# Turning softmax probabilities with VectorE block transposes and a swap through HBM instead of TensorE transposes

## The diff under test

The exponentials stay in PSUM, written over the scores. VectorE transposes them there in blocks of 32 x 32 into blkT in SBUF, four instructions a pair. A 32 x 32 block transpose turns each block but leaves it on its group of 32 partitions, so the four groups still have to be swapped: SyncE stores blkT to a buffer in HBM (852 KB, two such buffers) and reads it back with four transfers, one for each group of 32 partitions, into blkP (one buffer). ScalarE copies blkP as the high part into probsT and GpSimd subtracts to get the low part (before: VectorE); probsT now has two buffers. The next load of blkP waits until GpSimd has read it. Scores of pair g+2 are computed ahead of the product of pair g, and the queries of pair g+3 are formed inside it. Score chunks are 384, 384, 384 and 450 columns wide (before: 400, 400, 400 and 402). GpSimd's split of the next context is cut into pieces that follow its subtractions in the steps 1 to 6 of a batch, and the context transposes move one pair earlier. Some weight transposes of the next stage move into the last step.

```diff
-    CW = (SL - 1) // NC
+    CW = 3 * P
...
-    CT_STEP = NT - 2
+    CT_STEP = NT - 3
...
-    probs = sb("probs", [P, 2, SL])
-    probsT = sb("probsT", [P, 2, NJ, P], F32R)
+    blkP = sb("blkP", [P, Q, NJ, 32])
+    probsT = sb("probsT", [P, 2, 2, NJ, P], F32R)
...
+    spill = [nc.dram_tensor(f"spill{n}", [P, Q * NJ * 32], F32, kind="Internal").ap() for n in range(2)]
...
+            def step(b, t, first, last):
+                g = b * NT + t
+                sp.wait_ge(blk_ready, g + 1)
+                if not (first and t < 2):
+                    sp.wait_ge(p_loaded[t % 2], (b * (NT // 2) + t // 2) * 16 * Q)
+                sp.dma_start(spill[t % 2], blkT[:].rearrange("p c j i -> p (c j i)")).then_inc(blk_stored, 16)
+                if not (first and t == 0):
+                    sp.wait_ge(p_ready, g)
+                sp.wait_ge(blk_stored, 16 * g + 16)
+                for c in range(Q):
+                    sp.dma_start(blkP[32 * c:32 * c + 32, :, :, :].rearrange("p a j i -> p a (j i)"),
+                                 spill[t % 2].rearrange("(a k) (c n) -> c k a n", a=Q, c=Q)[c]).then_inc(p_loaded[t % 2], 16)
...
+            def p_low(b, t):
+                pool.wait_ge(p_hi, b * NT + t + 1)
+                pool.tensor_tensor(probsT[:, t % 2, 1, :, :].rearrange("p j (a i) -> p a j i", a=Q), blkP[:],
+                                   probsT[:, t % 2, 0, :, :].rearrange("p j (a i) -> p a j i", a=Q).bitcast(F32),
+                                   ALU.subtract).then_inc(p_ready, 1)
...
-            def t_hi(b, t, i, last):
...
+            def p_high(b, t, first):
+                act.wait_ge(p_loaded[t % 2], (b * (NT // 2) + t // 2 + 1) * 16 * Q)
+                if not (first and t < 2):
+                    act.wait_ge(av_filled, b * NT + t - 1)
+                act.activation(probsT[:, t % 2, 0, :, :].rearrange("p j (a i) -> p a j i", a=Q), blkP[:], ACT.Copy
+                               ).then_inc(p_hi, 1)
...
+            def blocks(g):
+                dve.wait_ge(exp_first, g + 1)
+                if not (isinstance(g, int) and g == 0):
+                    dve.wait_ge(blk_stored, 16 * g)
+                for n in range(NC - 1):
+                    dve.transpose(blkT[:, :, 3 * n:3 * n + 3, :].rearrange("p c j i -> p j c i"),
+                                  ps[:, SC + n, 0:CW].rearrange("p (j c k) -> p j c k", c=Q, k=32))
+                dve.wait_ge(exp_done, g + 1)
+                dve.transpose(blkT[:, :, JA:NJ, :].rearrange("p c j i -> p j c i"),
+                              ps[:, SC + NC - 1, :].rearrange("p (j c k) -> p j c k", c=Q, k=32)).then_inc(blk_ready, 1)
...
             def step(b, t, first, last):
...
+                if more:
+                    pe.wait_ge(blk_ready, g + 2)
+                    pe.wait_ge(qp_ready, g + 3)
+                    for n in range(NC):
...
                         scores_chunk(n)
...
+                        if n == 1 + spread and before:
+                            o_transposes(g - 1)
+                    if before:
+                        by_wv(pt, g - 1)
...
                 pe.wait_ge(ctx_ready, b + 1)
+                pe.wait_ge(p_ready, g + 1)
                 for j in range(NJ):
...
-                    pe.matmul(ps[:, ACC, :], probsT[0:r, 0, j, :],
+                    pe.matmul(ps[:, acc_bank(t, last), :], probsT[0:r, t % 2, 0, j, :],
```

More of the change, by code:

```diff
@@ L40, in perceiver_layer @@
     NC = 4
-    CW = (SL - 1) // NC
+    CW = 3 * P
     CL = (NC - 1) * CW
-    SLP = NC * CW + 2
+    SLP = SL + 1
+    Q = P // 32
+    JA = CL // P
     HID = w_gate.shape[0]
@@ L46, in perceiver_layer @@
     SCALE = float(DH) ** -0.5
-    assert NC * CW + 1 == SL and CW % 2 == 0 and SQ == DH and 0 < JR < P and NT == 8
-    GROUPS = [(0, 4), (4, 8), (8, 12), (12, NJ)]
+    assert CL < SL < CL + 512 and SLP % 2 == 0 and SQ == DH and 0 < JR < P and NT == 8 and NJ - JA == Q
     CTG = [(0, 2), (2, 4), (4, 6), (6, 8), (8, 10), (10, 11), (11, 12), (12, NJ)]
-    NG, NCT = len(GROUPS), len(CTG)
-    RING = NT * NG + NCT
-    CT_STEP = NT - 2
+    NCT = len(CTG)
+    CT_STEP = NT - 3
     CT_AT = (0, 1, 5, 8, 11)
     CT_EARLY = len(CT_AT)
-    CT_NEED = [next(i for i, c in enumerate(CTG) if c[1] * P >= min((n + 1) * CW + 2 * (n == NC - 1), JF * P + 1)) + 1
+    CT_NEED = [next(i for i, c in enumerate(CTG) if c[1] * P >= (n + 1) * CW or c[1] == NJ) + 1 if n < NC - 1 else NCT
                for n in range(NC)]
@@ L86, in perceiver_layer @@
     rowsum = sb("rowsum", [P, 2])
-    rinv = sb("rinv", [P, 2])
+    rinv = sb("rinv", [P, 4])
     warm = sb("warm", [P, 8])
@@ L94, in perceiver_layer @@
     xnT = sb("xnT", [P, 2, KD, TOK], F32R)
+    blkT = sb("blkT", [P, Q, NJ, 32], at=xn_at)
+    tail_at = place[0] - 4 * KD * TOK
+    o_lo = sb("o_lo", [P, D], at=tail_at)
+    o_sb = sb("o_sb", [P, D], at=tail_at + 4 * D)
+    oT = sb("oT", [P, KD, P], at=tail_at + 8 * D)
+    bo_row = sb("bo_row", [P, D], at=tail_at + 12 * D)
     heads_at = place[0]
@@ L117, in perceiver_layer @@
     ctxs = sb("ctxs", [P, 2, NJ, 2, D], F32R)
+    qp = sb("qp", [P, 2, KD, P], F32R)
     assert place[0] <= nc.sbuf_usable_end, place[0]
@@ L186, in perceiver_layer @@
         ring_filled, ring_hi, ring_freed = sem("ring_filled"), sem("ring_hi"), sem("ring_freed")
-        scores_filled, row_max, neg_max, exp_done, sum_done, rinv_ready = (
-            sem("scores_filled"), sem("row_max"), sem("neg_max"), sem("exp_done"), sem("sum_done"), sem("rinv_ready"))
+        scores_filled, row_max, neg_max, exp_first, exp_done, sum_done, rinv_ready = (
+            sem("scores_filled"), sem("row_max"), sem("neg_max"), sem("exp_first"), sem("exp_done"), sem("sum_done"), sem("rinv_ready"))
+        blk_ready, blk_stored, p_loaded = sem("blk_ready"), sem("blk_stored"), [sem(f"p_loaded{n}") for n in range(2)]
+        p_hi, p_ready = sem("p_hi"), sem("p_ready")
         av_filled, olo_ready, o_ready = sem("av_filled"), sem("olo_ready"), sem("o_ready")
@@ L206, in perceiver_layer @@
         WT_N = 16 + 9
+        WT_EARLY = 3
         FFN_N = 2 * NM
@@ L245, in ct_base, with after, acc_bank @@
         def ct_base(b):
-            return 0 if isinstance(b, int) and b == 0 else b * RING - NG
-        def t_base(b, t, last):
-            return NCT + b * RING + t * NG + (NCT if t > CT_STEP and not last else 0)
+            return b * NCT
+        def after(b, t, n):
+            return (b, t + n) if t + n < NT else (b + 1, t + n - NT)
+        def acc_bank(t, last):
+            return TP if last and t == NT - 2 else ACC
         def ring_bank(n):
@@ L294, in _, with load_nat @@
             load_raw(1)
[L295 to L303, removed]
+            def load_nat(n, w):
                 sp.dma_start(nat[n][:], w.rearrange("h p d -> (h p) d").rearrange("(r p) d -> p r d", p=P)
                              ).then_inc(nat_loaded, 16)
+            def step(b, t, first, last):
[10 more added lines that the diff above has]
+                                 spill[t % 2].rearrange("(a k) (c n) -> c k a n", a=Q, c=Q)[c]).then_inc(p_loaded[t % 2], 16)
+                if t == 0 and not first and not last:
+                    sp.wait_ge(ring_filled, ct_base(b) + NCT)
+                    sp.wait_ge(ctx_ready, b + 1)
+                    load_raw(b + 1)
+                if last and t == 2:
+                    sp.wait_ge(ring_filled, ct_base(NB - 1) + NCT)
+                    sp.wait_ge(ctx_ready, NB)
+                    sp.wait_ge(av_filled, NT * (NB - 1))
+                    for n, w in ((1, k_w), (2, v_w)):
+                        load_nat(n, w)
+                if last and t == NT - 1:
+                    load_nat(0, q_w)
+            for b in range(NB):
+                for t in range(NT):
+                    step(b, t, b == 0, b == NB - 1)
             sp.wait_ge(qp_filled, G)
@@ L338, in _ @@
                 pool.memset(qbd[lo:hi, :, :, DH - lo:P - lo], 0.0).then_inc(qbd_zeroed, 1)
[L340 to L365, removed]
+            def split_part(b, par, j0, j1, rows, done):
+                pool.tensor_copy(ctxs[0:rows, par, j0:j1, 0, :], raw[0:rows, j0:j1, :]).then_inc(ctx_hi, 1)
+                pool.wait_ge(ctx_hi, done + 1)
+                return pool.tensor_tensor(ctxs[0:rows, par, j0:j1, 1, :], raw[0:rows, j0:j1, :],
+                                          ctxs[0:rows, par, j0:j1, 0, :].bitcast(F32), ALU.subtract)
@@ new lines, in p_low @@
+            def p_low(b, t):
[3 more added lines that the diff above has]
+                                   ALU.subtract).then_inc(p_ready, 1)
+            pool.wait_ge(raw_loaded, 32)
+            pool.wait_ge(qbd_zeroed, 2)
+            split_part(0, 0, 0, JF, P, 0).then_inc(ctx_lo, 1)
@@ new lines, in _, with step @@
+            split_part(0, 0, JF, NJ, JR, 1).then_inc(ctx_ready, 1)
+            PARTS = [(0, 2), (2, 4), (4, 6), (6, 8), (8, 10), (10, JF)]
+            NP = len(PARTS) + 1
+            def step(b, t, first, last):
```

(206 more changed lines are left out.)

32 lines of the change are left out of this document (11 added, 21 removed).

## The computation

```python
q = (Q @ WQ).reshape(N, ql, HEADS, DK)
k = (K @ WK).reshape(N, kl, HEADS, DK)
v = (V @ WV).reshape(N, kl, HEADS, DV)
compat = jnp.einsum('nqhk,nlhk->nhql', q, k) / math.sqrt(DK)
weights = jax.nn.softmax(compat, axis=3)
attn = jnp.einsum('nhqk,nkhv->nqhv', weights, v).reshape(N, ql, HEADS * DV)
return attn @ WO + bO
...
x = x + _L0_xattn_ref(_layernorm(x), ctx, ctx, WQ, WK, WV, WO, bO)
```

## Where the time went without the edit

| | |
|---|---|
| time, median of 3 runs | 921.04 us (920.98 to 922.81) |
| span of the profiled execution | 918.6 us (its own time is not listed apart from the three runs) |
| PE busy (TensorE matmul) | 899.7 us, 98% |
| DVE busy (VectorE) | 526.5 us, 57% |
| ACT busy (ScalarE) | 441.3 us, 48% |
| POOL busy (GpSimd) | 126.3 us, 14% |
| chain that ended last | PE 93%, DVE 5%, ACT 1%, issue 1% |
| DMA over the span | 26.17 MB, mean 28 GB/s |

### One profiled run, no edit

One profiled execution on the slowest core, in us unless ns is written; L12 is line 12 of the kernel. 1 busy time (PEld: TensorE's weight loads), 2 busy tenths in 40 slices (PEclk: granted clock), 3 DMA queues, 4 the chain that ended last, 5 costly groups with the idle time before them and its releaser, 6 DMA issues.

```text
span 918.6 us, 16003 instructions
## 1 busy us (share of the span) xinstructions
PE 899.7 (98%) x5978; PEld 842.7 (92%) x5978; DVE 526.5 (57%) x1068; ACT 441.3 (48%) x999; POOL 126.3 (14%) x51
## 2 busy tenths in 40 slices
PE   6999999999999999999999999999999999999988
PEld 5899999999999999999999999999999998888988
DVE  7655555555555555565556555655555555778885
ACT  5544544444444544454445444544454444555552
POOL 6600030002100130004000400040000002380000
PEclk9999999999999999999999999999999999999999
DMA  7100020002000100010002000100004001130000
GB/s 243 74 1 1 1 72 1 1 1 73 0 0 0 71 0 0 0 71 0 0 0 71 0 0 0 39 32 0 0 0 138 1 1 47 58 116 1 2 1 24
DMA packets 14193, 26.17 MB, mean 28 GB/s; under 512 B 2760, under 2 KB 12240, under 8 KB 13136
## 3 DMA queue, kind: packets, MB, share of 16 engines
q1 hardware_dynamic: 11504, 25.18, 7.9%
q10 hardware_dynamic: 2656, 0.53, 0.3%
HBM read 25.18 MB, written 0.52 MB: 28 GB/s over the span
## 4 chain that ended last, share of the span: by engine, by line
PE 93%; DVE 5%; ACT 1%; issue 1%; DMA 0%; DVEq 0%
PE ps L1046 31%; PE ps L1139 21%; PE ps L1141 11%; PE ps L1031 10%; PE ps L966 7%; PE ps L1037 3%; PE ps L1061 3%; PE ps L1021 2%; PE ps L1054 2%; PE ps L1263 1%; PE ps L1341 1%; DVE heads L881 1%; PE ps L1277 1%; DVE xn L657 1%; DVE fp L813 1%
## 5 line engine op out<-in xcount | busy, mean ns | idle before, releaser
L1046 PE MATMUL ps<-ctxT,qp 128*128 128x400 f32 (+1 forms) x1536 | 334.0, 358 | 0.2
L1139 PE MATMUL ps<-ctxs,probsT 128*128 (+2 forms) x832 | 309.5, 409 | 0.0
L1046 PEld LDWEIGHTS ps<-ctxT,qp 128*128 128x128 f32 x1536 | 264.2, 189 | 4.8 <-DVE ctxT L699 1.9
L1141 PE MATMUL ps<-ctxs,probsT 128*128 (+2 forms) x832 | 231.9, 279 | 0.0
L706 DVE TENSOR_TENSOR probsT<-ps,probsT 128x512 fp32r<-128x512 f32 (+1 forms) x256 | 150.2, 588 | 126.6 <-ACT probsT L456 125.5
L1139 PEld LDWEIGHTS ps<-ctxs,probsT 128*128 128x128 f32 (+1 forms) x832 | 156.6, 188 | 29.3
L456 ACT ACTIVATE probsT<-ps 128x512 fp32r<-128x512 f32 (+1 forms) x256 | 132.0, 516 | 86.9 <-PE ps L1031 86.1
L1141 PEld LDWEIGHTS ps<-ctxs,probsT 128*128 128x128 f32 (+1 forms) x832 | 157.3, 189 | 0.0
L1031 PE MATMUL ps<-ident,probs 128*128 128x128 f32 (+1 forms) x832 | 132.8, 273 | 2.2 <-issue 1.2
L1031 PEld LDWEIGHTS ps<-ident,probs 128*128 128x128 f32 (+1 forms) x832 | 102.1, 140 | 11.9 <-issue 1.8
L466 ACT ACTIVATE probs<-ps,negmax 128x1200 f32<-128x1200 f32 x64 | 80.8, 1262 | 61.1 <-DVE negmax L727 61.1
(11 more groups left out here) (101 smaller groups left out, 936.4 us busy)
## 6 DMA issues: line engine op xcount, KB each, us to landing
raw<-in_ctx_dram SPq DMA_DIRECT2D x8, 1536.0 KB
WKs<-in_L_xattn_WK_dram SPq DMA_DIRECT2D x4, 256.0 KB, 5.1
WQs<-in_L_xattn_WQ_dram SPq DMA_DIRECT2D x4, 256.0 KB, 6.1
WVs<-in_L_xattn_WV_dram SPq DMA_DIRECT2D x1, 1024.0 KB, 11.9
nat<-in_L_attn_q_w_dram SPq DMA_DIRECT2D x1, 1024.0 KB, 5.4
nat<-in_L_attn_k_w_dram SPq DMA_DIRECT2D x1, 1024.0 KB, 8.0
nat<-in_L_attn_v_w_dram SPq DMA_DIRECT2D x1, 1024.0 KB, 10.3
WOs<-in_L_xattn_WO_dram SPq DMA_DIRECT2D x1, 1024.0 KB, 5.1
```

Source lines behind the costliest of these rows:

```text
L1046: ins = pe.matmul(ps[:, SC + n, 0:w], qp[:, a, k, :], ctxT[:, c, k, n * CW:n * CW + w], start=(r == 0), stop=(r == len(order) - 1))
L1139: pe.matmul(ps[:, ACC, :], probsT[0:r, 0, j, :], ctxs[0:r, b % 2, j, :, :].rearrange("p a d -> p (a d)"), start=(j == 0), stop=False)
L1141: ins = pe.matmul(ps[:, ACC, 0:D], probsT[0:r, 1, j, :], ctxs[0:r, b % 2, j, 0, :], start=False, stop=(j == NJ - 1))
```

## Measured

The kernel now needs 1.1% more time.

The changed kernel takes 931.17 us (928.12 to 932.64, 4 runs) against 921.01 us before: ratio 1.0109, 95% interval 1.0092 to 1.0127, so about 10 us slower. The direction was as forecast; the size, +29 us, was not, though the time lies inside the range. The profiled execution took 928.12 us, with a span of 926.3 us.

A forecast was written before the change was run, and what follows sets the result against it. The prediction took the serial load, copy and subtraction loop on single blkP, about 12.0 us a pair, to replace TensorE as the bound: 921 + 34 + 15 - 15 = 955, stated as 950 us, 8 in 10 within 882 to 1010 us.

The forecast's parts named there:

- +29 us: Whole kernel: the predicted slowdown, 950 us against the 921 us before; slower was given 0.64.
- the exchange through the single buffer: Attention loop: load, ScalarE copy and GpSimd subtraction run serially on blkP, about 12.0 us a pair.
- hand-overs: Loop on blkP: passing between load, copy and subtraction, put at 0.4 us a pair.
- a pair 0.5 us longer than before: Attention loop: the blkP loop exceeds the present period by 0.5 us, +34 us over 63 pairs.
- the ends (+15): Attention's start (some 15 us before the first product, partly under scores) and last two pairs without scores: together about +15 us.
- the context transposes (-15): TensorE's context transposes, 2.9 us in seven batches, now fall into slack: -15 us.
- TensorE's share of the change: Attention loop: 13 transposes a pair fewer, about 1.4 us, so TensorE alone would need 10.0 us a pair.
- the narrow quarters: Load of blkP: four quarters of 32 partitions make it nearer 6 us than 4.7 at full rate, an estimate.
- 880 us: Strongest opposite case: quarters land at full rate in 4.7 us, loop 10.7 us, about 880 us; faster was given 0.33.
- the 92 us that TensorE was relieved of: Whole kernel: about 92 us less if TensorE alone, at 10.0 us a pair, set the time.

## Afterwards

### Why the prediction was right in direction and wrong in size

The main cause of the outcome: the 1.43 us a pair that TensorE was relieved of could not be had, because two other loops, nearly equal in length, replaced it as the limit. One is the exchange through the single buffer blkP (load 5.78, copy 1.59, subtraction 3.78 us, hand-overs 0.1: 11.25 us a pair); the other runs from the scores through maximum, exponentials, block transposes and query split back to the next scores in the same PSUM banks (10.99 us). TensorE alone would need 10.0. With a second blkP alone the kernel took 915.35 us and pairs of 10.93 us; with VectorE's last row maximum and query split moved ahead in its program alone 930.5 us; with both 873.41 us and pairs of 10.06 us. Against the changed kernel's 931.17 us that is 15.8 and 0.7 us for the single edits and 57.8 us for the two: both loops were the cause, and neither alone. The little that was left of the gain (pairs of 11.25 against 11.43 us before, some 11 us in 63 pairs) was more than lost at the start of the attention (15.8 us) and at its end (waits of 9.3 us), which is why the kernel ended 10 us slower. The share of the ends is read from the traces; no run takes them away.

That the direction came out right was luck. The forecast made the kernel slower by a pair 0.5 us longer than before, 34 us in all, and let the ends (+15) and the context transposes (-15) cancel. The pair came out 0.2 us shorter, and the ends alone made the kernel slower.

- TensorE's share of the change, 10.0 us a pair without the transposes, was right: 10.06 us where nothing else limited.
- That the exchange through the single buffer would set the pair was right. Its size, 12.0 us, was the term that failed. It measured 11.25 us: load 5.78 (forecast 6), copy 1.59 (1.9, scaled up from a copy of 512 elements), subtraction 3.78 (3.7), hand-overs 0.1 (0.4). The copy and the hand-overs make 0.6 of the 0.75 us. 0.75 us too much in 63 pairs is 47 us, and it turned a small gain per pair, 0.2 us, into a loss of 0.5. (12.0 less 11.43 is 0.57 us, 36 us in 63 pairs and not 34; and the 852 KB of the load are 832 KB in the unit of the 1,024 KB rows, which makes 4.6 us and not 4.7. Neither changes the outcome.)
- The Trainium skill ("GPSIMD Engine Reference", section Elementwise — side-by-side cycle accounting) gives 4,497 ns for a two-input fp32 addition of 2,048 elements, which makes an estimate of 2.2 ns an element. This trace agrees with 3,762 ns for a subtraction of 1,664, 2.3 ns.
- The load was rightly put at nearly 6 us, but for a reason that had only been guessed, the narrow quarters. One load of the same bytes, straight back, was in use 1.32 us sooner (4.46 us after its issue and not 5.78), and the three issues it saved are 1.41 us of SyncE's time; whether the issues or the narrow quarters made the difference no run separates. By the Trainium skill ("SBUF — State Buffer", section Door 1: The DMA port swizzle) 32 partitions reach only half of the ports. No run here shows a cost of that.
- The second loop was missing. The forecast named 880 us as the time if only the load became fast; with the exchange alone taken off the limit, by a second buffer and not by a faster load, it was 915.35 us, since the scores held the pair at 10.93 us. A loop that a change shortens has to be compared with every other loop through the same buffers, the PSUM banks of the scores here.
- The context transposes were to give back 15 us from slack, of the 20 us that 2.9 us in seven batches make. In the traces a batch of eight pairs, from product to product and without the first batch, took 94.8 us before and 92.2 to 95.3 us after (mean 93.2); of these 1.6 us the shorter ordinary pairs account for 7 x 0.18 = 1.3 us. So next to nothing of the 15 us came. One pair in each batch still takes 13.8 us. In it ScalarE's copy of blkP stands behind five copies of the context (L488) in program order and starts only when they are through, 8.3 us after the load's issue and not 5.8:

```profile
479.89 1.73 SPq L318 DMA_DIRECT2D blkP<-spill  x4
...
487.73 0.60 ACT L488 ACTIVATE ctxT<-ps 128x512 fp32r<-128x512 f32 x1 [1.67 <-PE ps L1051]
...
488.23 1.59 ACT L494 ACTIVATE probsT<-blkP 128x1664 fp32r<-128x1664 f32 x1
```

  That is not all that holds this pair: with two buffers of blkP and VectorE's changed order together it is 13.9 us long as well, so its cause stays open in part.
- The ends were put at +15 us. The first product starts 15.8 us later: three rounds of scores now stand before it (two before the change), and the second and third wait 2.93 and 4.72 us for VectorE's block transposes and query split of the round before. At the end, where no scores are left, TensorE waits 6.43 and 2.89 us for GpSimd's subtraction. So the ends cost about 25 us, 10 more than forecast; behind the last product 1.8 us came back.

The loop came out 47 us better than forecast; the credit for the context that did not come (some 15 us) and the ends (some 10 us) took part of that back, and so the time still fell inside the range.

Even with the second buffer and VectorE's changed order together, at TensorE's own 10.06 us a pair, the kernel gains about 47 us and not the 92 us that TensorE was relieved of: the first product still starts at 52.8 us and not 38.1, and the pair with the context transposes is still 13.9 us long.

### What to carry to other kernels

When work is taken off the engine that bounds a loop, write down each loop through a reused buffer, from the release to the next release, and add it up from rows; the gain ends at the longest of them. Two loops of equal length hide each other: an edit that shows nothing alone may be worth a lot with a second one, so try them together before either is given up. Here a second buffer and a changed order of VectorE's instructions made the difference between 10 us slower and 47 us faster. And an engine that copies for two loops ties them together by its program order, so look at what stands ahead of what there too.

### What the runs showed of the hardware that was not expected

TensorE's granted clock fell where it had been waiting. These are stretches of the changed kernel (start:end us, length, busy us of PE, PEld, DVE, ACT and POOL, then the clock as a share of 2.4 GHz, DMA share and GB/s):

```profile
24.00:29.00 5.00, 5.00 (x30) 4.81 (x29) 2.72 (x6) 2.51 (x5) 2.75 (x3) 1.00 0.28 60
...
35.00:43.00 8.00, 7.65 (x28) 7.56 (x28) 2.04 (x5) 0.00 (x0) 0.00 (x0) 0.60 0.67 206
...
48.00:54.00 6.00, 6.00 (x25) 5.89 (x26) 1.09 (x1) 0.00 (x0) 3.19 (x1) 0.72 0.65 219
...
774.00:780.00 6.00, 5.69 (x21) 4.99 (x22) 0.00 (x0) 0.38 (x1) 0.17 (x1) 0.60 0.80 187
```

And the score rounds and the product in them, from the timeline:

```profile
24.51 4.65 PE L1067 MATMUL ps<-ctxT,qp 128*128 128x384 f32 x24
...
35.35 7.41 PE L1067 MATMUL ps<-ctxT,qp 128*128 128x384 f32 x24 [2.93 <-DVE blkT L747]
...
47.92 6.18 PE L1067 MATMUL ps<-ctxT,qp 128*128 128x384 f32 x24 [4.72 <-DVE qp L752]
...
774.31 0.77 PE L1156 MATMUL ps<-ctxs,probsT 128*128 128x512 f32 x1 [6.43 <-POOL probsT L379]
```

After waits of 2.93, 4.72 and 6.43 us the engine ran part of the next stretch at the lower level, 1.2 GHz (a mean of 0.60 to 0.72 of full speed): 24 score matmuls took 7.41 and 6.18 us instead of 4.65. So the two waits at the start cost their own length, 7.65 us together, and then 2.8 and 1.5 us more in the rounds that followed; both are part of the 15.8 us. What the lower clock cost after the wait of 6.43 us at the end is not shown. In the loop itself, with waits of 0.5 to 0.75 us a pair, the clock stayed at 1.00 (429 to 441 us).

VectorE's block transpose of fp32 out of PSUM took 0.56 us for 128 x 384 and 0.67 us for 128 x 512 on average, and the four of a pair 2.2 us in the timeline (1.51 + 0.67). A store of 832 KB to HBM landed in 3.4 us, less than the 4.4 us of one load of the same bytes.
